# Edge lists of a graph layer loaded as rows and turned by TensorE during the projection, with separate semaphores for the two stores of a pair

## The edit

In `project`:

- All four lists are loaded as rows, one a block ([BLOCKS, P*B], `load_rows`): 118 rows of 7,168 bytes and the last one by itself. `dst` is loaded once. Four memsets of the last 23 rows (rows 96 to 118), one a list, run on DVE ahead of the loads of source and type, where one such and four small ones stood.
- The list work is done in rows: places, message rows (as f32), the check and the run flags by DVE. PE turns `place_rows`, `weight_rows`, `src_f_rows` and `msg_f_rows` into `local`, `weight`, `src_idx` and `msg_idx` in 16 rounds of four (or two) steps, one round behind the products of each pair from 7 to 22. ACT takes the even rounds out of PSUM (f32), DVE the odd ones (to int32), one iteration later.
- ACT takes over two copies of the sources (j = 5, 6), the bf16 places (j = 9, 11), and the scaling of the three masks (j = 26, 29, 32). The masks are made by DVE from `local` in steps 19 to 24.
- `run_flags` is stored from [BLOCKS, P, 2]: 1,024 bytes a row. The last target of the block before comes from the scratch rows (`prev_i`).
- DVE's list steps begin at j = 5 in place of 7; the wait for the biases and the first bias copy move from ahead of w_lo's work to behind moments(2).
- `rows_out` becomes `kv_out` and `hT_out`; turned_whole waits for the hT store alone, keys_values for the kv store alone.

In `attend`, three semaphores of one DVE chain become one; the waits stand at the same places.

```diff
-                    sp.dma_start(two(kv_rows, j), kv[u][:, :, :]).then_inc(rows_out[u], 16)
+                    sp.dma_start(two(kv_rows, j), kv[u][:, :, :]).then_inc(kv_out[u], 16)
-                                 hT[u][:, :, :, :].rearrange("k t n c -> k (t n) c")).then_inc(rows_out[u], 16)
+                                 hT[u][:, :, :, :].rearrange("k t n c -> k (t n) c")).then_inc(hT_out[u], 16)
-            def load_list(tile, flat, landed):
-                pool.dma_start(tile[:, 0:FULL, :], flat[0:FULL * P * B].rearrange("(s p b) -> p s b", p=P, b=B)
+            def load_rows(tile, flat, landed):
+                pool.dma_start(tile[0:FULL, :], flat[0:FULL * P * B].rearrange("(s e) -> s e", e=P * B)
                                ).then_inc(landed, 16)
-            load_list(dst_i, dst, dst_in)
-            load_list(src_idx, src, src_in)
-            load_list(type_i, etype, src_in)
+            pool.wait_ge(rows_set, 5)
+            load_rows(src_rows, src, src_in)
+            load_rows(type_rows, etype, src_in)
-            load_list(weight, eweight, weight_in)
+            load_rows(weight_rows, eweight, weight_in)
-            pool.dma_start(run_flags.rearrange("s (p j) -> p s j", j=2), flags[:, :, :]).then_inc(list_stores, 16)
+            pool.dma_start(run_flags[:, :], flags[:, :, :].rearrange("s p j -> s (p j)")).then_inc(list_stores, 16)
-                wait(act, rows_out[u], 32 * (j // 2))
+                wait(act, hT_out[u], 16 * (j // 2))
+            def sources(half):
+                act.wait_ge(src_in, 64)
+                nc.scalar.copy(src_f_rows[:, half_rows[half]], src_rows[:, half_rows[half]]).then_inc(src_f_got, 1)
+            def row_places(half):
+                nc.scalar.copy(local_row[:, :].rearrange("s (t p) -> s p t", t=B)[:, parts, :],
+                               place_rows[:, :].rearrange("s (p t) -> s p t", t=B)[:, parts, :]).then_inc(rows_got, 1)
+            def list_taken(r):
+                act.wait_ge(turn_put, r + 1)
+                nc.scalar.copy(turned_list(r)[2], turned_list(r)[3]).then_inc(turn_f_got, 1)
+            def scale_mask(n, mask):
+                act.wait_ge(row_list_got, MESSAGES + 2 * n)
+                nc.scalar.activation(mask[:, :, :], mask[:, :, :], ACT.Copy, scale=NEG)
+            def list_turned(r):
+                wait(pe, turn_i_got if r % 2 else turn_f_got, r // 2)
+                for k, t in enumerate(range(steps_of.start, steps_of.stop)):
+                    last = nc.tensor.transpose(out[:, k, :], rows[:, t, :], ident[0:BLOCKS, 0:BLOCKS])
+                last.then_inc(turn_put, 1)
-                wait(dve, rows_out[u], 32 * (j // 2))
+                wait(dve, kv_out[u], 16 * (j // 2))
```

## What the kernel has to compute

```python
h = relu(layernorm(x))
q = (h @ Wq + bq) * scaling;  k = h @ Wk + bk;  v = h @ Wv + bv     # 8 heads of 32
s = einsum('edh,edh->eh', q[dst], k[src])                          # one score a head and edge
attn = softmax of s over the edges of each target node
x = x + segment_sum(attn * v[src], dst) @ Wo + bo
h = relu(layernorm(x))
msg = einsum('nf,rfo->rno', h, weight)[edge_type, src] * edge_weight * sigmoid(gate[edge_type, src])
x = x + relu(segment_sum(msg, dst))
```

## The kernel as it stood

| what | value |
|---|---|
| median of three runs | 6575.36 us (6575.32 to 6583.27) |
| the profiled execution's own time | 6588.0 us |
| its span in the trace | 6586.4 us |
| mean granted TensorE clock | 0.811 of full speed |
| PE busy | 4644.4 us, 71% |
| DVE busy | 3254.0 us, 49% |
| ACT busy | 2212.6 us, 34% |
| POOL busy | 3213.9 us, 49% |
| DMA | 1084.24 MB, mean 165 GB/s |
| first gather of `attend` (end of `project`) | 317.87 us after the span's start |

### Profiler output for the unedited kernel

How to read it: one execution, slowest core, us unless ns; L and a number is a source line. 1 busy time by engine, 2 the same in 40 slices (tenths; PEclk the granted TensorE clock), 3 DMA queues, 4 the chain that set the end, 5 groups by cost and what they waited for, 6 DMA issues and landing times. The chain is left out here.

```text
span 6586.4 us, 61008 instructions
## 1 busy us (share of the span) xinstructions
PE 4644.4 (71%) x18677; PEld 3530.9 (54%) x18677; DVE 3254.0 (49%) x6713; ACT 2212.6 (34%) x4582; POOL 3213.9 (49%) x3363
## 2 busy tenths in 40 slices
PE   5658788777788787879999999645544455444454
PEld 4446555555555565658888888433333333333333
DVE  5557777777777777754554544312222122222121
ACT  3345555545555555545555555200000000000000
POOL 1056666666666666610000000466666666666666
PEclk8878888888888888879999999767666676667677
DMA  7756766666766666745445454433333333333333
GB/s 180 189 176 209 214 212 208 210 208 210 213 210 210 207 208 211 212 141 197 192 193 194 191 196 191 140 103 109 102 106 103 104 107 104 106 105 105 103 106 98
DMA packets 413708, 1084.24 MB, mean 165 GB/s; under 512 B 75221, under 2 KB 193262, under 8 KB 388292
## 3 DMA queue, kind: packets, MB, share of 16 engines
q0 software_dynamic: 215344, 660.43, 34.8%
q1 hardware_dynamic: 198036, 419.88, 17.9%
HBM read 790.82 MB, written 289.13 MB: 164 GB/s over the span
## 5 line engine op out<-in xcount | busy, mean ns | idle before, releaser
L1440 POOL DMA_INDIRECT msg_in<-msg_rows,msg_idx x1666 | 1597.8, 959 | 2131.2 <-POOLq L1031 1344.6
L770 POOL DMA_INDIRECT kvg<-kv_rows,src_idx x1666 | 1581.6, 949 | 986.4 <-issue 500.1
L1502 PE MATMUL sum_ps_c<-msg_in,hot 128*128 128x256 f32 x3332 | 1109.6, 486 | 1176.5 <-DMA msg_in<-msg_rows,msg_idx 636.7
L1502 PEld LDWEIGHTS sum_ps_c<-msg_in,hot 128*128 128x128 f32 x3332 | 807.1, 247 | 1473.2 <-issue 1268.7
L968 PE MATMUL sum_ps<-kvg,onehot 128*128 128x264 f32 x3332 | 1011.4, 475 | 170.0 <-issue 137.0
L968 PEld LDWEIGHTS sum_ps<-kvg,onehot 128*128 128x128 f32 x3332 | 790.9, 242 | 369.9 <-issue 195.4
L1458 DVE SCALAR_TENSOR_TENSOR result<-sums_c,x_in 128x256 f32<-128x256 f32 x119 | 50.7, 426 | 1895.4 <-ACT sums_c L1490 1716.0
L1490 ACT COPY sums_c<-sum_ps_c 128x256 f32<-128x256 f32 x119 | 44.3, 372 | 2358.9 <-remote 2168.5
L958 PE MATMUL qe_ps<-q_win,onehotT 128*128 128x256 f32 x3332 | 598.9, 319 | 318.0 <-issue 171.9
L958 PEld LDWEIGHTS qe_ps<-q_win,onehotT 128*128 128x128 f32 x3332 | 484.6, 211 | 464.9 <-issue 425.7
L1336 PE MATMUL big_ps<-w_hi,h_hi 128*128 128x512 f32 x1568 | 664.7, 424 | 0.0
(11 more groups left out here) (192 smaller groups left out, 4982.9 us busy)
## 6 DMA issues: line engine op xcount, KB each, us to landing
msg_rows<-msg SPq DMA_DIRECT2D x196, 1024.0 KB, 3.9
local_wide<-local_rows SPq DMA_DIRECT2D x119, 448.0 KB
kvg<-kv_rows,src_idx POOLq DMA_INDIRECT x1666
msg_in<-msg_rows,msg_idx POOLq DMA_INDIRECT x1666
kv_rows<-kv_two SPq DMA_DIRECT2D x48, 512.0 KB, 3.2
agg_rows<-sums SPq DMA_DIRECT2D x119, 132.0 KB
hT_win<-hT_rows SPq DMA_DIRECT2D x119, 128.0 KB
x_in<-x_rows SPq DMA_DIRECT2D x119, 128.0 KB
```

The lines of the kernel that those rows point to most:

```text
L770: pool.indirect_dma_start(out=kv[u][:, t, 0:2 * D], out_offset=None, in_=kv_rows, in_offset=bass.IndirectOffsetOnAxis(ap=src_idx[:, i, t:t ...
L1440: pool.indirect_dma_start(out=msg[u][:, t, :], out_offset=None, in_=msg_rows, in_offset=bass.IndirectOffsetOnAxis(ap=msg_idx[:, i, t:t + 1 ...
L1502: last = nc.tensor.matmul(sum_ps[u][:, :], hot[u][:, t, :], msg[u][:, t, :], start=t == 0, stop=t == B - 1 and isinstance(i, int) and i == 0)
```

## Measured

Faster: a run takes 1.0% less time than it did.

The changed kernel takes 6507.26 us (median of four runs, 6504.48 to 6526.02) against 6576.41 for the kernel before. The ratio is 0.9897, with a 95% interval of 0.988 to 0.9915: faster by 1.03%, some 69 us. The prediction was 6478 in a range of 6462 to 6509, so direction and range held, and the gain was 69 where 97 was forecast. The range held by 2 us: its upper end was the price of a rival, and the forecast's own range, 6462 to 6492, was missed.

What follows compares the result with a forecast made beforehand. `project` was taken to be paced by the kv store's landing and stalled by short-packet list traffic. Its terms summed to 220.8 us against 317.87, 97 less, taken off the median 6575.36: 6478 us, range 6462 to 6509.

Steps and rivals of the forecast that it cites:

- The pulse: In `project`, a quiet period of 4.41 us from copy to copy, set by the kv store's landing (3.2 us).
- The next bound: In `project` with stores apart: the loop through three engines at 3.5 us a beat, 46 beats making 161.0 us.
- The flags' short packets: Late in `project`, the run flags' store took 41.3 us to land; the copy at 232.07 us waited 22.03 us.
- those of the lists: Early in `project`, six beats take 61.3 us where 26.4 would do, so the list loads cost 35 us.
- DMA didn't become the bound: Rival for `project`: at 300 GB/s DMA limits beats to 4.0 to 4.4 us; 12 to 22 more, 6495; chance 0.17.
- the row-load rival: In `project`, row loads stall the stores like the old list loads: 35 us in place of 4, 6509; chance 0.06.
- the best course: For `project`: first copy at 14.7, list work 14, nothing for loads and clock; 111 us less, 6464.
- First two beats: Start of `project`, with PE cold as before: 5.5 and 4.3 us, together 9.8.
- The bf16 casts: ACT's two bf16 copies of 896 elements in `project`: 0.9 us each, or 2.2 by a DVE row.
- Evacuations of 476 values: Eight on DVE and eight on ACT, from PSUM in `project`: 0.5 us each, 5 in sum; 1.2 each if dear.
- Clock dips: In `project`, at the start and beside loads: 3 us, between 0 and 8; otherwise a clock of 1.00 expected.
- First copy: Start of `project`: the first hT copy at 15.5 us after the span's start, 14.7 at best, 26 at worst.

Runs made afterwards that it cites:

- the second profile: The changed kernel run once more without an edit, against the kernel before: 6478.95 us against 6549.17, ratio 0.9895.
- The second profile of an unchanged `project`: The kernel before with only attention's three semaphores merged into one: 6551.69 us against 6552.38, ratio 0.9997.

## Review

### Why the prediction was right, and where it was off

**The mechanism** was right in its main parts. The pulse was the kv store's landing: with the stores apart alone, beats fall to 3.4 to 3.5 us and 41 us are gained. The next bound was the loop through ACT, DVE and PE, summed to 3.5 and measured at 3.46, with PE itself full beside it. The flags' short packets cost what the beats said, 25 us against 27 read from the trace. For those of the lists, read as 35, no run stands alone: the lists as rows with the flags' store bring 35 together, so the lists themselves bring some 10, after paying for their new work. `attend`'s merged waits cost nothing (0.9997). DMA didn't become the bound: 291 GB/s at 84% beside quiet beats, x landing in 3.5 us. The rival that row loads stall like the old ones was right in kind, not in size: the one that was moved costs 3 to 8 us by its place, where the old ones were read as 35 together.

**That the time fell into the range** is in part luck. 6507 is the price of the row-load rival (6509, chance 0.06), which is not what happened; without that rival's price as its upper end the range would have missed. The lower end is off as well: the best course adds up to 109 us less and not 111, and the spread of 8 us that the text puts on both sides is in neither end.

**How many engines share a row load.** The four loads landed in 7.3, 8.2, 8.3 and 11.5 us; the slowest, the types, was issued right behind the sources. By the general rule of the Trainium skill (DMA: Bandwidth & Descriptors, "Why a DMA increments its semaphore by 16 and not by 1") two engines would have carried each load, in an estimated 14.6 us from that page's figure for one engine. All four are faster, so the trace speaks for the exception that the page names for some direct copies of this queue; how many engines carried them it doesn't show.

**The sum** put the first gather at 220.8; it came at 233.7 and 234.8. The terms that were mis-sized:

- First two beats 9.8 and two more of 3.5: 16.8, and 4 for all row loads. Measured 27.9 us for these four (30.4 in the second profile), where DVE stands 4.6 for the biases and twice for x (14.3 in the whole of `project`). Off by 7 to 10. The first four beats took 30.5 before, so they gained 0 to 3 in all. That it is the row loads of source and type that reach into the first pairs is likely, but no run shows it alone.
- The bf16 casts, 0.9 taken and 2.2 as the other end: measured 4.3. Beats of 7.4 instead of 4.2, 6.4 for both. The 2.2 was DVE's row for the same order of access; another engine's row is no bound for ACT, and the 0.9 that I took leaves the stride out.
- Evacuations of 476 values, 0.5 taken, 1.2 the other end: measured 1.0. By the run with the other order this cost about 3.
- Clock dips, 3 taken: the granted clock was 0.90 and 0.93 in the first two stretches of 50 us and 1.00 from 100 to 200 us. Not told apart from the stalls that go with it.
- In the other direction: from the fifth beat on, 44 beats took 178.5 us, where the terms give 175 (154 at 3.5, 18 of list work, 3 of clock). With 6.4 for the casts and 3 for the evacuations above, the rest came out some 6 below its terms.
- First copy 15.5: 17.29 and 15.45. Tail 9.5: 10.1.

**The step that lost most** is another: the difference against one execution. The gain of 97 was worked out against a `project` of 317.9 us, and the same 97 were taken off the median, though I had noted that the profiled execution lay 12.6 above it. The second profile of an unchanged `project` gave 311.9, and its median run about 306. So of the 28 us that are missing in the gain, 13 are the terms above, and about 12 were in all likelihood never there to be had, because the profiled execution's `project` was longer than usual; 3 stay open. That it was `project` that was long rests on few looks: starts of 17.2 and 26.0 us for the same code, first gathers of 311.9 and 317.9, and the medians. How often each occurs was not measured.

### What to carry to other kernels

When two stores of one step share a semaphore and are issued one step apart, the earlier buffer's owner waits for the later store; give each its own, and then sum up every engine's work a step, because what was hidden is now on the path. A term that comes out of stalls (short packets, queues) can vary from execution to execution: before taking it off the median, ask how far the profiled execution lies from it, and take the excess off the gain. Price a strided copy by a row with the same stride on the same engine, and try the other loop order first: it changed 4.3 us to 1.8 and 1.0 to 0.6 here.

### What the runs showed that I had not expected

- ACT casting 896 values a partition to bf16, written 256 bytes apart, takes 4.3 us, and 1.8 written side by side and read 56 bytes apart; from int32 to f32 with neither stride it takes 0.93.
- 476 values from PSUM take 1.00 us on ACT and DVE alike when written 56 bytes apart, and 0.57 and 0.65 when written in runs of 16 bytes, although the read is then the strided one.
- A wait for a store hides another engine's work only if that work doesn't stand ahead of the store: DVE's list work ahead of keys_values made the kv store late, and of the 28 us that list work costs with the stores apart, the shared semaphore hid 10.
- In a quiet beat of 3.46 us PE is at work 99% of the time, beside a loop through three engines of the same length.
- One of twelve profiled executions held a stall of 17 us in `attend` with no releaser in the trace.
